# Expert attention regrouped: one step per pair of heads, four job banks, a two-bank PSUM region per pair

### Which function is being tuned?

```python
def _gate(x, Wsel):
    s = jax.nn.sigmoid(jnp.einsum('bsd,hed->bhse', x, Wsel))
    _, idx = jax.lax.top_k(s, K)
    mask = jax.nn.one_hot(idx, E, dtype=s.dtype).sum(-2)
    return s * mask

def _moe_attn(x, Wq, Wk, Wv, Wo, Wsel_v, Wsel_o):
    q = _rope(jnp.einsum('bsd,hdp->bhsp', x, Wq))
    k = _rope(jnp.einsum('bsd,hdp->bhsp', x, Wk))
    gv = _gate(x, Wsel_v)
    v = jnp.einsum('bsd,bhse,hedp->bhsp', x, gv, Wv)
    att = jax.nn.softmax(jnp.einsum('bhsp,bhtp->bhst', q, k) / np.sqrt(P), axis=-1)
    o = jnp.einsum('bhst,bhtp->bhsp', att, v)
    go = _gate(x, Wsel_o)
    return jnp.einsum('bhsp,bhse,hepd->bsd', o, go, Wo)
```

### Which lines change?

The middle stage now takes two heads a step, eight steps a batch, with no drain steps between batches.
- The shared job banks become four, used in turn. Scores, turned probabilities and output of a pair use the same two-bank region one after the other, and two such regions alternate.
- The maximum, the turned high and low parts, the additions of the experts and the split of the values each take both heads in one instruction. GpSimd no longer writes the high part of the values; ScalarE does, between two GpSimd instructions.
- The probabilities are no longer divided by their row sums. The inverse row sums multiply the output gates instead, once a batch.
- The logits of both gates come in one job, and both are picked in one series of 17 VectorE steps on twice the width instead of two of 15; the reciprocal is taken of the two chosen entries only.
- The loop turn holds two batches, so that the turned input and the gates have two buffers and are not copied.
- The low part of the output weights is stored to DRAM (16 x 128 x 1024 float16) and loaded again at the start of the last stage, in four pieces.

Cut to its core:

```diff
+def every_pair_of_batches(eng, body):
+
+    with eng.Fori(0, B // 2 - 1) as k:
+        body(2 * k, 0, False)
+        body(2 * k + 1, 1, False)
+    body(B - 2, 0, False)
+    body(B - 1, 1, True)
...
-        shared = [bank("shared0"), bank("shared1")]
-        score = [bank("score0"), bank("score1")]
-        turned = [bank("turned0"), bank("turned1")]
-        out_ps = [bank("out0"), bank("out1")]
+        shared = [bank(f"shared{n}") for n in range(4)]
+        pair_ps = [ctx.enter_context(nc.psum_tensor(f"b_pair{n}", [P, 2 * ST * S], F32)) for n in range(2)]
...
+        for s in range(PAIRS):
+            body += [f"{value_job(s, 0)}.{st}" + later(s) for st in range(ST)] + [turn_job(s)]
+            body += [f"{value_job(s, 1)}.{st}" + later(s) for st in range(ST)]
+            body += {1: ["xT+"], 2: ["sel+"], 7: ["gT0", "gT1"]}.get(s, [])
+            body += [f"p{QK_STEPS[s]}.{st}+" for st in range(ST)] if s in QK_STEPS else []
+        jobs = Jobs(front, body, 4)
...
+            def sum_halves(i, s, k, last=False):
+
+                name = f"v{k}.1+" if i is None else f"{value_job(s, k)}.1" + later(s)
+                jobs.wait_read(pool, i, name, last)
+                if i is not None:
+                    pool.wait_ge(v_ready, PAIRS * i + s + 1)
+                nc.gpsimd.tensor_tensor(partial[:, k], mixed[:, k, :, 0:4, :], mixed[:, k, :, 4:8, :], ALU.add)\
+                    .then_inc(mixed_read, 1)
...
+            def sum_experts(i, j):
+
+                pool.wait_ge(mixed_read, H * i + 2 * j + 2)
+                chain.inc(nc.gpsimd.tensor_tensor(summed[:, :, 0:2, :], summed[:, :, 0:2, :], summed[:, :, 2:4, :],
                                                   ALU.add))
                 chain.wait(pool)
...
+            def values_low(i, j):
+
+                pool.wait_ge(v_high, PAIRS * i + j + 1)
+                v = v_sb[:, j % 2].rearrange("p k h t d -> p k (h t) d")
+                nc.gpsimd.tensor_tensor(v[:, LO], summed[:, :, 2, :], v[:, HI], ALU.subtract).then_inc(v_ready, 1)
...
+            def scale_gates(i, par, steps):
+
+                if 0 in steps:
+                    dve.wait_ge(exp_done, PAIRS * i + PAIRS)
+                    chain.inc(nc.vector.reciprocal(inv_sum[:], row_sum[:, par].rearrange("p t h -> p (t h)")))
+                if 1 in steps:
+                    chain.wait(dve)
+                    nc.vector.tensor_tensor(out_gate[:].rearrange("p t (h e) -> p (t h) e", e=E),
+                                            gate[:, par, 1].rearrange("p (g e) -> p g e", e=E),
+                                            inv_sum[:].unsqueeze(2).broadcast_to([P, G, E]), ALU.mult)\
+                        .then_inc(gates_scaled, 1)
...
+            def row_max(i, s):
+
+                dve.wait_ge(score_done, 1 if i is None else PAIRS * i + s + 2)
+                n = 0 if i is None else (s + 1) % 2
+                nc.vector.tensor_reduce(neg_max[:, n, :], pair_ps[n][:].rearrange("p (q k) -> p q k", k=S),
                                         AXX, ALU.max, negate=True).then_inc(max_done, 1)
...
+                for s in range(PAIRS):
+                    more = s < PAIRS - 1 or not last
+                    ahead = par if s < PAIRS - 1 else nxt
+                    if more:
                         row_max(i, s)
+                        mix(i, s, 0, 0, ahead, last)
+                    between(s, 0)
+                    turned_low(i, s)
+                    if more:
+                        mix(i, s, 0, 1, ahead, last)
+                    if s < PAIRS - 2 or not last:
+                        job_low(i, turn_job(s), qk_parts(s), last)
+                    if more:
+                        mix(i, s, 1, 0, ahead, last)
+                    between(s, 1)
+                    if more:
+                        mix(i, s, 1, 1, ahead, last)
+                    between(s, 2)
...
+            def exponent(i, s, k, par):
+
+                n = 0 if i is None else (s + 1) % 2
+                h = 2 * ((s + 1) % PAIRS) + k
+                if k == 0:
+                    act.wait_ge(max_done, 1 if i is None else PAIRS * i + s + 2)
+                for qt in range(ST):
+                    lo = (2 * k + qt) * S
+                    step = nc.scalar.activation(probs[:, n, k, qt, :], pair_ps[n][:, lo:lo + S], ACT.Exp,
+                                                bias=neg_max[:, n, 2 * k + qt:2 * k + qt + 1],
+                                                accum_out=row_sum[:, par, qt, h:h + 1])
+                if k == 1:
+                    step.then_inc(exp_done, 1)
+
+            def turned_high_part(i, j):
+
+                act.wait_ge(turned_done, PAIRS * i + j + 1)
                 act.wait_ge(pv_done, PAIRS * i + j + 1)
...
+            def values_high(i, j):
+
+                act.wait_ge(v_summed, PAIRS * i + j + 1)
+                act.wait_ge(pv_done, PAIRS * i + j + 1)
+                v = v_sb[:, j % 2].rearrange("p k h t d -> p k (h t) d")
+                nc.scalar.copy(v[:, HI], summed[:, :, 2, :]).then_inc(v_high, 1)
...
+                for s in range(PAIRS):
+                    more = s < PAIRS - 1 or not last
+                    if more:
+                        exponent(i, s, 0, par if s < PAIRS - 1 else nxt)
+                    turned_high_part(i, s)
+                    if more:
+                        exponent(i, s, 1, par if s < PAIRS - 1 else nxt)
+                    values_high(i, s)
+                    if s < PAIRS - 2 or not last:
+                        job_high(i, turn_job(s), qk_parts(s), last)
+                    if s == 1:
                         act.wait_ge(next_loaded, 16 * i + 16)
...
+                        read_qk(i, QK_STEPS[s])
+                    read_heads(i, s)
...
+            def scores(i, s):
+
+                if i is None:
+                    jobs.wait_read(pe, None, "qkT0+")
+                else:
+                    pe.wait_ge(heads_read, PAIRS * i + s + 1)
...
             def weigh_values(i, j):
 
+                pe.wait_ge(v_ready, PAIRS * i + j + 1)
+                pe.wait_ge(probs_low, PAIRS * i + j + 1)
                 for kt in range(ST):
...
+            def batch(i, par, last):
+                nxt = 1 - par
+                for s in range(PAIRS):
+                    more = s < PAIRS - 1 or not last
+                    ahead = par if s < PAIRS - 1 else nxt
+                    if more:
+                        scores(i, s)
+                        values(i, s, 0, 0, ahead, last)
+                    turn_probs(i, s)
+                    if more:
+                        values(i, s, 0, 1, ahead, last)
+                    if s < PAIRS - 2 or not last:
+                        turn_qk(i, turn_job(s), last)
+                    if more:
+                        values(i, s, 1, 0, ahead, last)
+                        values(i, s, 1, 1, ahead, last)
+                    if s == 1 and not last:
+                        turn_x(i, i + 1)
+                    if s == 2 and not last:
+                        jobs.wait_read(pe, i, "xT+")
+                        gate_logits(i, nxt)
+                    if s == 7:
                         turn_gates(i, last)
+                    if s in QK_STEPS and not last:
+                        project_qk(i, QK_STEPS[s], nxt)
+                    if s < PAIRS - 2 or not last:
+                        jobs.wait_read(pe, i, turn_job(s), last)
+                    weigh_values(i, s)
+
+            every_pair_of_batches(pe, batch)
...
         shared = [bank("shared0"), bank("shared1")]
 
         ffn_loaded, w_high = sem("ffn_loaded"), sem("w_high")
+        low_loaded = [sem(f"low_loaded{n}") for n in range(4)]
         w_split = sem("w_split")
...
                 load_gates(0, j)
+                sp.dma_start(wo_low[:, 4 * j:4 * j + 4, :], low_dram[4 * j:4 * j + 4, :, :].rearrange("n p m -> p n m"))\
+                    .then_inc(low_loaded[j], 16)
...
             def accumulate(i, n):
                 pe.wait_ge(scaled_done, STEPS * i + n + 1)
+                if isinstance(i, int) and i == 0 and n % 4 == 0:
+                    pe.wait_ge(low_loaded[n // 4], 16)
                 if n == 0 and not (isinstance(i, int) and i == 0):
```

More of the change, by code:

```diff
@@ L41, with __init__ @@
 class Jobs:
-    def __init__(self, front, body):
-        self.front, self.body = front, body
-        assert len(front) % 2 == 0 and len(body) % 2 == 0
+    def __init__(self, front, body, banks=2):
+        self.front, self.body, self.banks = front, body, banks
+        assert len(front) % banks == 0 and len(body) % banks == 0
         self.done = self.free = None
@@ L734, in phase_expert_attention @@
[L734 to L753, removed]
+        def later(s):
+            return "+" if s == PAIRS - 1 else ""
+        def value_job(s, k):
+            return f"v{(2 * s + 2 + k) % H}"
+        def turn_job(s):
+            return f"qkT{s + 2}" if s < PAIRS - 2 else f"qkT{s + 2 - PAIRS}+"
```

(140 more changed lines are left out.)

496 lines of the change are left out of this document (198 added, 298 removed).

### What did one profiled run look like?

How to read it: one execution, slowest core, us unless ns; L and a number is a source line. 1 busy time by engine, 2 the same in 40 slices (tenths; PEclk the granted TensorE clock), 3 DMA queues, 4 the chain that set the end, 5 groups by cost and what they waited for, 6 DMA issues and landing times. The chain is left out here.

```text
span 3397.2 us, 72051 instructions
## 1 busy us (share of the span) xinstructions
PE 2929.9 (86%) x23520; PEld 1987.5 (59%) x23520; DVE 2502.6 (74%) x5062; ACT 1763.7 (52%) x4393; POOL 1565.7 (46%) x2383
## 2 busy tenths in 40 slices
PE   5888888888788888888888888889689999999996
PEld 3666666666444444444444444444478888888885
DVE  5667676676777777777777777777578787777774
ACT  5667676676455555555555555555433434343432
POOL 2233233232366666566566666666314242424243
PEclk9999999999899999999999999999899999999998
DMA  2111111110000000000000000000497878787872
GB/s 88 36 34 44 39 34 44 35 38 30 20 27 23 23 23 26 17 26 19 26 26 23 23 23 26 17 26 16 128 212 166 188 167 186 168 188 168 187 169 50
DMA packets 89392, 238.62 MB, mean 70 GB/s; under 512 B 9856, under 2 KB 55552, under 8 KB 72960
## 3 DMA queue, kind: packets, MB, share of 16 engines
q1 hardware_dynamic: 89344, 238.00, 27.5%
HBM read 206.51 MB, written 31.46 MB: 70 GB/s over the span
## 5 line engine op out<-in xcount | busy, mean ns | idle before, releaser
L136 PE MATMUL b_shared<-expert_weights,b_srcT 128*128 128x512 f16 x3072 | 731.9, 388 | 65.7 <-ACT b_gateT L1127 37.7
L136 PE MATMUL c_acc<-output_weights,expert_weights 128*128 128x256 f16 x6144 | 702.2, 274 | 81.8 <-DVE expert_weights L1497 65.6
L136 PEld LDWEIGHTS c_acc<-output_weights,expert_weights 128*128 128x128 f16 x6144 | 592.6, 98 | 179.7 <-DVE expert_weights L1497 90.8
L827 POOL TENSOR_TENSOR b_partial<-b_mixed 128x256 f32<-128x256 f32 x512 | 378.1, 746 | 487.4 <-DVE b_mixed L964 472.1
L136 PEld LDWEIGHTS b_shared<-expert_weights,b_srcT 128*128 128x128 f16 x3072 | 291.8, 100 | 435.8 <-issue 45.2
L300 POOL TENSOR_SCALAR a_probs<-a_probs,a_inv_sum 128x256 f32<-128x256 f32 x512 | 240.4, 483 | 564.4 <-DVE a_inv_sum L357 562.9
L964 DVE TENSOR_TENSOR b_mixed<-b_shared,b_gate 128x512 f32<-128x512 f32 x512 | 348.4, 686 | 193.8 <-PE b_shared L136 180.1
L1576 ACT CAST expert_weights<-c_gated 128x1024 f16<-128x1024 f32 x256 | 257.3, 1011 | 384.4 <-DVE c_gated L1490 384.3
L1497 DVE TENSOR_TENSOR expert_weights<-c_gated,expert_weights 128x1024 f16<-128x1024 f32 x256 | 311.8, 1218 | 107.2 <-ACT expert_weights L1576 107.2
L1490 DVE TENSOR_TENSOR c_gated<-expert_weights,c_headsT 128x1024 f32<-128x1024 f32 x256 | 331.5, 1295 | 43.1 <-DMA expert_weights<-gateT_scratch 30.3
L1098 ACT CAST b_probsT<-b_turned 128x512 f16<-128x512 f32 x256 | 149.8, 585 | 341.4 <-PE b_turned L1212 341.4
(11 more groups left out here) (129 smaller groups left out, 5082.2 us busy)
## 6 DMA issues: line engine op xcount, KB each, us to landing
expert_weights<-gateT_scratch SPq DMA_DIRECT2D x256, 512.0 KB, 8.7
headsT_scratch<-b_headsT SPq DMA_DIRECT2D x64, 256.0 KB, 2.4
c_headsT<-headsT_scratch SPq DMA_DIRECT2D x32, 512.0 KB, 9.1
a_raw_next<-in_b_weights SPq DMA_DIRECT2D x16, 656.0 KB, 3.9
b_raw_next<-in_c_wo SPq DMA_DIRECT2D x16, 512.0 KB, 3.8
a_x_in<-in_x SPq DMA_DIRECT2D x16, 256.0 KB, 3.3
a_ctx_raw<-in_ctxT SPq DMA_DIRECT2D x16, 256.0 KB, 3.4
a_mask<-in_mask SPq DMA_DIRECT2D x16, 256.0 KB, 2.7
```

The lines of the kernel that those rows point to most:

```text
L136: mm = nc.tensor.matmul(out, lhs(a), rhs(b), start=(first and n == 0), stop=(last and n == len(PASSES) - 1))
L827: nc.gpsimd.tensor_tensor(partial[:, st], mixed[:, st, 0:4, :], mixed[:, st, 4:8, :], ALU.add)\
```

### What were the times without the change?

| of the kernel before | |
|---|---|
| median of 3 runs | 3397.89 us (3395.4 to 3401.03) |
| the profiled execution, its span | 3399.03 us, 3397.2 us |
| TensorE, VectorE, ScalarE, GpSimd busy over the span | 86%, 74%, 52%, 46% |
| TensorE, VectorE, ScalarE, GpSimd busy in 1000 to 1100 us | 87.43, 77.03, 52.55, 60.89 us of 100 |
| first and last copy of a pair's output in the middle stage | 933.7 and 2421.2 us |

### What was expected?

TensorE was taken to bound the middle stage: 93.7 us a batch become 82.5 + 5.6 = 88.1, saving 90 us. With 5 us for the reload, 3398 - 90 + 5 = 3313 us, between 3260 and 3385.

### What happened to the run time?

Change in run time: -4.1%.

The changed kernel took 3258.07 us (median of 4 runs, 3255.16 to 3261.14) against 3399.28 us (4 runs): a ratio of 0.9586, 95% interval 0.957 to 0.9603. That is 141 us less. The prediction was 3313 us, with a range from 3260 to 3385.

The account below looks back on a forecast made before the run.

Parts of the forecast that it names:

- waits for job banks: Middle stage: of TensorE's waits for banks and operands, about 11.2 us a batch, nearly all were expected to go.
- TensorE's own work stays: Middle stage: TensorE's busy time was taken to remain 82.5 us a batch after the change.
- The new wait: Middle stage: scores wait until ScalarE has copied the previous pair's output, 0.7 us eight times a batch, 5.6 us a batch.
- the rest hides: Last stage: of 4.2 MB reloaded, only the first piece of 1.05 MB delays the start, by about 5 us.
- the division of the probabilities: Middle stage: removing it takes 16 us of ScalarE a batch, none directly on TensorE; it pays by making banks free earlier.
- The strongest way to the other side: Middle stage: if the one-region-a-pair loop takes 12 us a step, a batch takes 96 us, the kernel 3440; chance of slower 0.12.

### Why was the prediction right and where it was wrong?

The direction and the mechanism held: TensorE bounded the middle stage, and the change removed its waits for job banks. They were 79.7 us in eight batches before, and are 10.0 us after. The main cause of the outcome is the four banks: with two banks and everything else as changed, the kernel took 3493.2 us, 235 us more than the changed kernel's 3258.1 us and 2.7% more than the kernel before. TensorE's bank waits were then 13.3 us a batch in place of 1.25. So without the banks the other parts together lose time; what lets four banks fit in the place of two is that scores, turned probabilities and output of a pair share a region. The Trainium skill ("Perfetto Trace Analysis", section Optimizing Tensor Performance) says that independent groups of matmuls should go round different PSUM banks so that emptying one overlaps the matmuls of the next. The trace agrees, with 13.3 us of bank waits a batch at two banks and 1.25 at four.

The size was wrong, 141 us measured and 86 forecast, and the step that failed is "TensorE's own work stays". The prediction kept 82.5 us of busy time a batch; it is 77.3 us after, and 16 x 5.2 = 83 us come from there. The waits had a second price that the sum left out: after some of its stalls, TensorE was granted the lower of its two clocks (a mean of 0.97 in the middle stage before, 0.75 in a window of 5 us just behind a stall of 1.9 us), and its matmuls took longer while it was counted as busy: the same 12 matmuls behind the same wait of 2.44 us took 2.76 us in a batch where the clock stayed at 1.00, and 4.26 us in the next, where it was 0.80 to 0.86. With two banks the same instructions took 81.1 us a batch at 0.97, against 77.3 us at 1.00 with four; so 3.8 of the 4.6 us of busy time that a batch lost come and go with the waits. The Trainium skill ("TensorE: Matmul & The Clock Gate", section A second HAM failure mode: psum-queue depth-cycling) tells of a kernel whose short idling between groups of matmuls, as it cycled through PSUM banks, let the clock swing between its two levels; the rows agree, with windows of 5 us between 0.75 and 1.00 before and at 1.00 after.

How much of the 3.8 us is the clock and how much the tails of groups that a wait cuts off was not measured by itself. An estimate for the clock: a mean of 0.97 is 6% of the 98.8 us of a batch with two banks at the lower level, 5.9 us; TensorE is busy for 82% of that batch, so for some 4.9 us of them, and loses half of these at half the clock, 2.4 us. The other 0.8 us of the 4.6 stay open but for 0.2 us: the gate logits come in 12 matmuls of 256 columns a batch in place of 24 of 128 (11.5 us busy in eight batches against 12.8). The order of the work does not account for them: with the eight transpositions of a pair split into two runs, as before the change, a batch took 84.3 us against 84.2. The 0.5 us between the 82.5 of the prediction and the 82.0 over eight batches come from the 100 us that it read.

The new wait was forecast at 0.7 us a step, 5.6 us a batch, as the only one left. It was 0.47 us, 3.45 us a batch; but 3.4 us of other waits stayed (for the split of the turned queries and keys 1.2, for banks 1.25, and 1.0 that comes once every two batches, which is how often the loop turns). Together 6.8 in place of 5.6, which takes back 16 x 1.24 = 20 us. The first output copy also came 6 us earlier, which no run explains.

The reload of the low weights was forecast at 5 us, the first piece, because "the rest hides". That term failed too: the stretch from the last output copy to the end grew by 19.3 us. The DMA share of 0.74 was a mean over the whole last stage, while in its first 79 us the engines are at 0.97 and move 231 GB/s, so added bytes wait there: 4.19 MB / 231 GB/s = 18 us. The trace of the kernel before could have told this, with a share of 0.95 at 233 GB/s in the 79 us after its last output copy. With one piece of four loaded, that stretch was 976.0 us long, as before the change, and the kernel took 3246.9 us, 11 us less. These stretches are of single executions and scatter by several us. The sum with the measured terms: 3313 - 83 + 20 - 6 + 14 = 3258 us.

The prediction put the division of the probabilities off TensorE's path, paying only by freeing banks earlier. Its removal is worth more than that allowed, and not by the banks: with the division back at the start of a step the kernel took 3368.4 us, although ScalarE had idle time there; TensorE waited for the multiplied probabilities for 6.6 us a batch, since the reciprocal ahead of them stood behind a late VectorE. With the same division half a step earlier it took 3296.4 us. So 72 us were the place; the other 38 us are what the division costs half a step earlier, most of it through an output copy that ScalarE makes later (a wait of 5.24 us a batch against 3.45). The wider instructions for maximum and turned parts account for about 17 us: with one head an instruction the kernel took 3275.5 us.

The strongest way to the other side, a chain from maximum to output of 12 us a step, did not come about: a step without projections took 8.7 us, from one product with the values to the next, and TensorE was busy for all of it but 0.47 us.

Left open: four job banks in the old order of work were not tried, as its scores, turned probabilities and outputs take six banks beside the two that are shared, so how much of the gain the banks alone would bring is not known. The merged gates, the missing drain steps and the loop turn of two batches were not undone.

### What carries over to other kernels?

Where the engine that sets the pace waits for many short hand-offs in a fixed order, count the waits by the bank or buffer that they wait for: if most of them are for the same few buffers, more of those are worth a wait elsewhere, here 8.75 us less of bank waits a batch for 3.45 us at a region used three times over. Price such waits with what the clock gives back, by comparing the busy time of the same instructions at both clocks, and do not carry busy time over as a constant. A short instruction that another engine's work depends on is placed where its own engine is early, not where its data is needed; and a transfer is priced by the DMA share of the stretch that it falls into, which the trace of the kernel before shows, not by a stage's mean.

### What did the runs show of the hardware that was not expected?

Instructions of VectorE and GpSimd that read and write SBUF alone can stretch each other. In the changed kernel the last gate addition on VectorE, two operands of 128 x 512 in SBUF, runs once a batch. It took 692 ns in the one case that lies ahead of all of GpSimd's additions in this stage (at 900.4 us, where the first of those starts at 915.4), and, since the mean of all 16 is 1578 ns, about 1.64 us in the others. Where the timeline shows one of these, two GpSimd additions of 128 x 512 overlap it and take 1.64 and 1.60 us, where the median of that shape is 1.27:

```profile
1504.58 1.64 POOL L844 TENSOR_TENSOR b_partial<-b_mixed 128x512 f32<-128x512 f32 x1 [1.46 <-DVE b_mixed L997]
1505.13 1.64 DVE L947 TENSOR_TENSOR b_gate<-b_scratch 128x512 f32<-128x512 f32 x1
...
1506.30 1.60 POOL L850 TENSOR_TENSOR b_partial<-b_partial 128x512 f32<-128x512 f32 x1
```

The rows read as if each waited for the one before it to end: the VectorE addition ends 0.55 us after the first GpSimd one, and the second GpSimd one 1.13 us after the VectorE one, a little under the 0.69 and 1.27 us that they take alone.

The longer addition is about 0.95 us a batch of VectorE's time, and so part of why its busy time fell by only 1.9 us a batch although it has fewer and wider instructions; no run isolated it.
